# Eight-core Flamingo block: transfers, row scores, gate chain and fp8 overflow rebuilt, with filler products between the last steps

## The chip, the cores and the metric

The kernel runs on the 8 cores of one Trainium2 chip (two dies, cores 0 to 3 and 4 to 7). Each core computes 256 rows of the output by itself; no core waits for another. The time is that of the slowest core, in microseconds of the device. The engines are TensorE (PE in the profile), VectorE (DVE), ScalarE (ACT), GpSimd (POOL) and SyncE (SP, which here only issues transfers).

## What is computed

`reference` takes x (4 x 512 x 128) and a context of 154 rows per batch element, and applies four residual steps:

```python
x = x + tanh(g_xattn[0]) * L0_xattn(layernorm(x), ctx, mask)      # 16 heads of 8, masked softmax, then @ Wu + bu
x = x + tanh(g_ffn[0])   * L0_ffn(layernorm(x))                   # 8 experts, 128 -> 256 -> 128, silu, top 2 by gate
x = x + tanh(g_xattn[1]) * L1_xattn(layernorm(x), ctx)            # keys cos((ctx@Wk + bk)@Wr + br), softmax, @ V
x = x + tanh(g_ffn[1])   * L1_ffn(layernorm(x))                   # bf16, x and kernel rounded to float8_e4m3fn, @, + bias
```

In the last step values beyond the range of float8_e4m3fn become NaN, and the kernel carries that.

## The kernel before

A core holds 256 rows of x as two tiles of 128 rows (s = 0 and 1) and the whole context of its batch element. All is written out by hand in one function, `flamingo_half`: small step functions for each engine, and a dictionary `ORDER` that lists for each engine in which order they run. `name:s:k` is a step of tile s with index k; a missing number is 0. Each engine runs its list strictly in order, and waits inside a step on semaphores that the other engines raise. So a step that waits holds up all that stands behind it in its list. `settled` lets VectorE or GpSimd wait for its own last result.

The stages, for each tile:

- **Start.** SyncE issues x and mask, waits for both (the two `wait_ge` ahead of L317), and then issues rows_sb, ctxw_sb, rest_sb, w1 and w2 (both `w_sb` in the profile) and kern. ScalarE issues ctx_wk and first. TensorE warms up with 14 products of zeros (`warm`, L1052), then makes the keys (`kx`, L801), turns xn0 (`xn0_t`), makes the queries in up to two parts (`q`, L835), the values (`vx`, L809 and L812), and for the later attention `kc`, `z`, `cen` and `v1` (L821 and L822; L821 adds the bias bv1 by a product with a row of ones). VectorE makes k_st (L612) from k_hi, copies its quarters into the block-diagonal kdiag (`k_dve`, L627), and makes qst (`q`, L650).
- **Scores.** For a tile and each of four head groups, `row` (L873, L874) computes all scores with the mask, and VectorE takes the row maximum (L656); `max` turns the maxima back onto TensorE, and VectorE shifts qst by them. Then `sc` computes the transposed scores in five units, ScalarE exponentiates them (L519), and `av` (L939) multiplies by values and by ones. `attn` on VectorE normalizes, `proj` multiplies by wu0, and VectorE adds x_bu. Beside it ScalarE makes w1_hi (`w_up`, L494) and VectorE w1_lo (`w_lo`, L619) for a two-part f16 product, and GpSimd makes the mask bias, x_bu (L375) and the eight operations of the cosine arguments (`zred`, L399 to L406).
- **Experts.** norm1 (GpSimd takes the inverse root, `rstd`, L354), xn_hi and xn_lo, `gate` (L968), the top two and their weights (`pick`), `up` (L985 to L987) with Silu on ScalarE, `down` (L1003, f32), and VectorE's weighted sum. `khat` and `wqk` prepare the second attention.
- **Tail.** `x2_t`, `s1` (L1018), softmax, `p1_t` (L1024), `o1` (L1031) and x (L759), norm3, xb (L597), `xq` (L1037 turns xb; VectorE rounds to float8 in five operations, fv L772 to xq_t L607), `y1` (L1043 with the rounded values, L1045 with the overflow that GpSimd made at L411 and L412), and y_s, y_b and x (L779 to L781), which SyncE stores per tile.

## Time and profile before

| | us |
|---|---|
| median of 3 runs | 65.19 |
| the runs | 64.11, 65.19, 65.19 |
| profiled execution, its own time | 64.69 |
| its span on the slowest core (core 6) | 62.7 |
| spans of the eight cores | 59.6 to 62.7 |

The span runs from a core's first to its last instruction; the execution's time has 2.0 us more around it. All numbers of the trace below are of core 6 in that one execution, and times are counted from the span's start. The mean granted clock of TensorE was 0.901 of full speed there, 0.930 and 0.933 on cores 1 and 2. A product takes two instructions, a weight load (PEld) that overlaps the one before it, and the product (PE); an f32 product is done in two passes, so it shows twice.

### The profile page before, as it was taken

To read this page: it belongs to the slowest core of one execution; us is meant where nothing else is said; L and a number is where in the kernel's file an instruction comes from. 1 tells how busy PE (TensorE), PEld (TensorE's weight loads), DVE (VectorE), ACT (ScalarE), POOL (GpSimd) and SP (SyncE) were. 2 spreads that over 40 slices of the span, in tenths; PEclk is the share of its full clock that TensorE was granted. 3 is DMA by queue.
4 is the path that set the end of the run, shared out by engine and by line. 5 is a ranking of instruction groups with operands and counts; after the bars stand their busy time and mean duration, and the time that the engine had idled before them with its cause. 6 is when DMAs were issued, how large, how long until landed. Compare 5 with 4: busy or idle time off the path is not lost.

```text
span 62.7 us, 1443 instructions; the slowest of 8 cores (59.6 to 62.7 us)
## 1 busy us (share of the span) xinstructions
PE 49.0 (78%) x538; PEld 36.9 (59%) x538; DVE 43.7 (70%) x137; ACT 25.8 (41%) x61; POOL 19.5 (31%) x47
## 2 busy tenths in 40 slices
...
DMA packets 1592, 3.42 MB, mean 55 GB/s; under 512 B 177, under 2 KB 1330, under 8 KB 1330
## 3 DMA queue, kind: packets, MB, share of 16 engines
...
q10 hardware_dynamic: 288, 0.35, 2.1%
...
q14 instruction: 2, 0.02, 0.1%
HBM read 3.20 MB, written 0.13 MB: 53 GB/s over the span
## 4 chain that ended last, share of the span: by engine, by line
PE 52%; DVE 21%; DMA 13%; issue 4%; ACT 2%; POOL 2%; SPq 1%; DVEq 0%
PE ps L1003 10%; PE ps L939 8%; DMA mask_sb<-mask 7%; DMA ctxw_sb<-w_ctx 6%; PE ps L907 4%; PE ps L873 4%; PE ps L874 3%; PE ps L1031 3%; PE ps L912 3%; DVE kdiag L627 2%; PE ps L985 2%; PE ps L987 2%; PE ps L986 2%; POOL rstd L354 2%; DVE inv_sum L675 2%
## 5 line engine op out<-in xcount | busy, mean ns | idle before, releaser
L354 POOL TENSOR_TENSOR rstd<-var_e,half_neg 128x1 f32<-128x1 f32 (+1 forms) x7 | 4.1, 582 | 27.8 <-DVE var_e L593 27.8
L1003 PE MATMUL ps<-w_sb,h_sb 128*128 128x128 f32 x64 | 8.9, 296 | 0.0
L1003 PEld LDWEIGHTS ps<-w_sb,h_sb 128*128 128x128 f32 x64 | 8.1, 204 | 0.2
L519 ACT ACTIVATE probs<-ps 128x512 f32<-128x512 f32 x10 | 5.7, 597 | 6.0 <-PE ps L912 4.6
L656 DVE TENSOR_REDUCE neg_max<-ps 128x4 f16<-128x616 f32 x8 | 6.3, 804 | 1.7 <-PE ps L874 1.7
L544 ACT ACTIVATE h_sb<-ps 128x512 f32<-128x512 f32 x8 | 4.7, 597 | 5.9 <-PE ps L987 5.9
L725 DVE SCALAR_TENSOR_TENSOR acc<-ps,wx,acc 128x128 f32<-128x128 f32 x14 | 4.9, 349 | 1.9 <-PE ps L1003 1.5
L1052 PE MATMUL ps<-const-float32-0.0 128*128 128x512 bf16 x14 | 5.4, 567 | 0.8 <-PEq L1128 0.8
L987 PE MATMUL ps<-xn_hi,w_lo 128*128 128x128 f16 x32 | 5.9, 224 | 0.0
L985 PE MATMUL ps<-xn_hi,w_hi 128*128 128x128 f16 x32 | 5.9, 224 | 0.0
L986 PE MATMUL ps<-xn_lo,w_hi 128*128 128x128 f16 x32 | 5.9, 224 | 0.0
L873 PE MATMUL ps<-kdiag,qst 128*128 128x308 f16 x16 | 4.4, 293 | 0.5 <-DVE kdiag L627 0.4
L874 PE MATMUL ps<-bias_st,identb 128*128 128x308 bf16 x16 | 4.4, 293 | 0.0
L1052 PEld LDWEIGHTS ps<-const-float32-0.0 128*128 128x128 bf16 x14 | 1.8, 134 | 3.9 <-issue 3.7
L494 ACT ACTIVATE w_hi<-w_sb 128x512 f16<-128x512 f32 x4 | 2.4, 625 | 2.7 <-DMA w_sb<-w 2.7
L939 PE MATMUL ps<-probs,v_col 128*32 128x128 f32 x64 | 3.3, 282 | 0.0
L650 DVE SCALAR_TENSOR_TENSOR qst<-q_hi,ctx_wk_sb,ps 128x256 f16<-128x256 f16 (+1 forms) x3 | 1.7, 569 | 2.3 <-ACT q_hi L504 2.3
L1037 PE MATMUL ps<-identb,xb 128*128 128x128 bf16 x2 | 0.5, 260 | 3.5 <-DVE xb L597 3.5
L986 PEld LDWEIGHTS ps<-xn_lo,w_hi 128*128 128x128 f16 x32 | 3.2, 100 | 0.1
L985 PEld LDWEIGHTS ps<-xn_hi,w_hi 128*128 128x128 f16 x32 | 3.2, 100 | 0.0
L987 PEld LDWEIGHTS ps<-xn_hi,w_lo 128*128 128x128 f16 x32 | 3.2, 100 | 0.0
L939 PE MATMUL ps<-probs,one_col 128*32 128x128 f32 x64 | 3.2, 273 | 0.0
...
## 6 DMA issues: line engine op xcount, KB each, us to landing
...
mask_sb<-mask SPq DMA_DIRECT2D x1, 154.0 KB, 4.6
...
out<-x SPq DMA_DIRECT2D x2, 64.0 KB, 1.5
```

What stands on the lines that cost most here:

```text
L354: nc.gpsimd.tensor_tensor(rstd[:, n, t], var_e[:, n, t], half_neg[:, t], ALU.pow).then_inc(rstd_ready[s], 1)
L519: nc.scalar.activation(probs[:, s, u, :], bank(SCB + n % 2), ACT.Exp).then_inc(probs_ready, 1)
L656: nc.vector.tensor_reduce(neg_max[:, s, g, :].rearrange("p (j r) -> p j r", r=ROWS)[:, :, MROW], quarters(ROWB + 2 * (g % 2)), X, ALU.max, ...
L725: nc.vector.scalar_tensor_tensor(out=acc[:, s, e % 2, :], in0=ps[:, DOWNB[v % 2], D * (e % 2):D * (e % 2) + D], scalar=wx[:, s, e:e + 1], ...
L873: nc.tensor.matmul(o, qst[:, s, g, :], kdiag[:, g, 2 * i:2 * i + 2, :], start=True, stop=False)
L874: last = nc.tensor.matmul(o, identb[:, :], bias_st[:, s, :].unsqueeze(1).broadcast_to([P, 2, T]), start=False, stop=True)
L939: last = nc.tensor.matmul(o[r, P * part:P * part + P], v, probs[:, s, u, P * j:P * j + P], start=(u == 0 and part == 0), stop=(u == NG and ...
L985: nc.tensor.matmul(o, w1_hi[:, f, :], xn_hi[:, s, :], start=True, stop=False)
L986: nc.tensor.matmul(o, w1_hi[:, f, :], xn_lo[:, s, :], start=False, stop=False)
L987: last = nc.tensor.matmul(o, w1_lo[:, f, :], xn_hi[:, s, :], start=False, stop=True)
L1003: last = nc.tensor.matmul(ps[:, DOWNB[v % 2], D * (e % 2):D * (e % 2) + D], h_sb[:, s, 2 * e + c, :], w2_sb[:, 2 * e + c, :], start=(c == ...
L1052: nc.tensor.matmul(bank(idle), zero.broadcast_to([P, P]), zero.broadcast_to([P, 4 * P]), start=True, stop=True)
```

## The change

- The wait of SyncE and the transfer of rows are gone; bv1 comes with rest_sb as 128 equal rows. v1 is computed late on TensorE, scaled by its gate on ScalarE, and gets its bias on GpSimd.
- A `row` step multiplies rows 0 to 63 and rows 64 to 127 of qst by their own half of kdiag instead of all rows by each half.
- ScalarE makes a scaled copy w1_s beside w1_hi, and GpSimd, no longer VectorE, makes w1_lo from both.
- In `pick` the copy of the indices to f32 goes, both gate weights are one operation, and both experts are compared in one operation and weighted in another.
- Overflow of x in the last step: VectorE takes each row's largest magnitude (`peak`), GpSimd makes from it a factor per row that is NaN beyond the range (three operations on one column), and y_s is scaled by it; the second product of `y1` is gone. y_s, y_b and x are now the steps `ys`, `yb` and `x4`.
- All orders change, and six groups of `warm`, 19 products of zeros by zeros with 512 columns, stand in TensorE's order from x2_t:1 on.

```diff
-                warm:7:14 kx xn0_t kc q xn0_t:1 q:0:1 vx q:1 row z row:0:1 cen v1 max row:0:2 row:0:3 sc sc:0:1
-                row:1 av max:0:1 row:1:1 row:1:2 sc:0:2 av:0:1 row:1:3 max:1 sc:0:3 av:0:2 sc:0:4 sc:1 max:1:1
-                av:0:3 av:0:4 sc:1:1 sc:1:2 av:1 proj sc:1:3 av:1:1 sc:1:4 av:1:2 av:1:3 xn1_t av:1:4 gate up
-                up:0:1 wqk proj:1 down down:0:1 up:0:2 xn1_t:1 up:0:3 down:0:2 down:0:3 up:1 gate:1 up:1:1 x2_t
-                down:1 up:1:2 s1 up:1:3 down:1:1 down:1:2 down:1:3 p1_t o1 x2_t:1 s1:1 xq p1_t:1 o1:1 xq:1 y1
-                y1:1
+                warm:7:14 kx xn0_t vx xn0_t:1 q q:0:1 q:1 kc row cen row:0:1 z row:0:2 max row:0:3 sc sc:0:1
+                row:1 av max:0:1 row:1:1 row:1:2 sc:0:2 sc:0:3 max:1 av:0:1 row:1:3 sc:0:4 av:0:2 sc:1 max:1:1
+                sc:1:1 av:0:3 av:0:4 sc:1:2 av:1 sc:1:3 proj sc:1:4 av:1:1 av:1:2 v1 av:1:3 xn1_t av:1:4 wqk gate
+                up proj:1 up:0:1 up:0:2 down up:0:3 xn1_t:1 down:0:1 up:1 gate:1 down:0:2 down:0:3 up:1:1 up:1:2
+                x2_t down:1 s1 up:1:3 down:1:1 down:1:2 down:1:3 p1_t o1 x2_t:1 warm:7:2
+                s1:1 warm:7:3 xq p1_t:1 warm:7:2 o1:1 warm:7:3 y1 warm:7:4 xq:1 warm:7:5 y1:1
                 """),
             "vector": listed("""
-                norm0 mask xn0 k_rows q k_dve k_dve:0:1 k_dve:0:2 k_dve:0:3 q:0:1 row row:0:1 q:1 max row:0:2
-                row:0:3 row:1 max:0:1 row:1:1 w_lo row:1:2 row:1:3 max:1 w_lo:0:1 max:1:1 w_lo:0:2 attn scales
-                w_lo:0:3 proj norm1 xn1 xn1_t attn:1 gate pick proj:1 norm1:1 down xn1:1 down:0:1 w_fp8 xn1_t:1
-                down:0:2 down:0:3 gate:1 norm2 pick:1 down:1 s1 down:1:1 down:1:2 p1_t down:1:3 norm2:1 o1 norm3
-                s1:1 xn3 xq p1_t:1 o1:1 norm3:1 xn3:1 xq:1 y1 y1:1
+                norm0 mask xn0 k_rows k_dve:0:3 k_dve:0:2 k_dve q k_dve:0:1 q:0:1 row row:0:1 row:0:2 max q:1
+                row:0:3 row:1 max:0:1 row:1:1 max:1 row:1:2 row:1:3 scales max:1:1 w_fp8 attn proj norm1 xn1
+                xn1_t attn:1 gate proj:1 norm1:1 pick xn1:1 down xn1_t:1 down:0:1 gate:1 down:0:2 down:0:3 norm2
+                pick:1 down:1 s1 down:1:1 down:1:2 p1_t down:1:3 norm2:1 o1 norm3 s1:1 xn3 xq p1_t:1 o1:1 norm3:1
+                ys xn3:1 yb xq:1 x4 ys:1 yb:1 x4:1
                 """),
             "scalar": listed("""
-                wk wq xn0_t kx xn0_t:1 q kc idents q:0:1 w_up q:1 z gates cen vhi sc sc:0:1 w_up:0:1 sc:0:2
-                w_up:0:2 w_up:0:3 sc:0:3 sc:0:4 sc:1 sc:1:1 sc:1:2 sc:1:3 sc:1:4 xn1_t khat gate up up:0:1 up:0:2
-                xn1_t:1 up:0:3 up:1 gate:1 x2_t wqk up:1:1 up:1:2 up:1:3 s1 p1_t x2_t:1 s1:1 p1_t:1
+                wk wq kx xn0_t xn0_t:1 q idents vhi q:0:1 gates kc cen q:1 z w_up sc sc:0:1 w_up:0:1 w_up:0:2
+                sc:0:2 sc:0:3 sc:0:4 sc:1 sc:1:1 w_up:0:3 sc:1:2 sc:1:3 sc:1:4 khat xn1_t up v1 gate up:0:1
+                up:0:2 xn1_t:1 wqk up:0:3 up:1 gate:1 up:1:1 x2_t up:1:2 up:1:3 s1 p1_t x2_t:1 s1:1 p1_t:1
                 """),
             "gpsimd": listed("""
-                early sums norm0 w_gate bias centre x_bu bias:1 zred bias_r norm1 norm1:1 norm2 w_fp8 norm2:1
-                norm3 norm3:1 xq xq:1
+                early norm0 bias centre x_bu bias:1 sums zred bias_r w_lo w_lo:0:1 w_lo:0:2 w_lo:0:3 norm1 w_gate
+                norm1:1 w_fp8 v1 norm2 norm2:1 norm3 xq norm3:1 xq:1
...
-            sp.wait_ge(x_in, 16)
-            sp.wait_ge(mask_in, 16)
-            sp.dma_start(rows_sb[:, :], w_rows[:, :]).then_inc(rows_in, 16)
...
+            def low_up_weights(_, u):
+
+                pool.wait_ge(w1_step, u + 1)
+                c, f = slice(UF * u, UF * u + UF), slice(UF * P * u, UF * P * u + UF * P)
+                nc.gpsimd.tensor_tensor(w1_lo[:, c, :].rearrange("p c f -> p (c f)"), w1_s[:, f],
+                                        w1_hi[:, c, :].rearrange("p c f -> p (c f)"), ALU.subtract
+                                        ).then_inc(ffn_w_set, 1)
+
...
+            def row_scale(s, _):
+                pool.wait_ge(peak_set[s], 1)
+                settled(nc.gpsimd.tensor_scalar(far[:, s, 0:1], peak[:, s:s + 1], s_inv[:, 0:1], OVER_A, ALU.mult, ALU.mult))
+                settled(nc.gpsimd.tensor_scalar(far[:, s, 1:2], far[:, s, 0:1], OVER_B, 0.0, ALU.mult, ALU.mult))
+                nc.gpsimd.tensor_tensor(s_row[:, s:s + 1], far[:, s, 1:2], s_prod[:, :], ALU.add).then_inc(over_ready[s], 1)
...
-                                     ACT.Copy, scale=WS).then_inc(w1_step, 1)
+                                     ACT.Copy, scale=WS)
+                nc.scalar.activation(w1_s[:, f], w1_sb[:, f], ACT.Copy, scale=WS).then_inc(w1_step, 1)
...
-                settled(nc.vector.max_index(top_i[:, s, :], top8[:, s, :], logits[:, s, :]))
-                settled(nc.vector.tensor_copy(top_f[:, s, :], top_i[:, s, 0:2]))
+                nc.vector.max_index(top_i[:, s, :], top8[:, s, :], logits[:, s, :])
                 dve.wait_ge(th_ready[s], 1)
                 dve.wait_ge(gates_set, 2)
-                nc.vector.tensor_scalar(gw[:, s, 0:1], th[:, s:s + 1], 1.0, half_gate[:, 0:1], ALU.add, ALU.mult)
-                settled(nc.vector.tensor_scalar(gw[:, s, 1:2], th[:, s:s + 1], 1.0, half_gate[:, 1:2],
-                                                ALU.subtract, ALU.mult))
-                for k in range(2):
-                    last = nc.vector.tensor_scalar(pick[:, s, k, :], cst("iota"), top_f[:, s, k:k + 1],
-                                                   gw[:, s, k:k + 1], ALU.is_equal, ALU.mult)
-                settled(last)
-                settled(nc.vector.tensor_tensor(wx[:, s, :], pick[:, s, 0, :], pick[:, s, 1, :], ALU.add))
+                settled(nc.vector.scalar_tensor_tensor(out=gw[:, s, :], in0=half_gate[:, 2:4], scalar=th[:, s:s + 1],
+                                                       in1=half_gate[:, 0:2], op0=ALU.mult, op1=ALU.add))
+                settled(nc.vector.tensor_tensor(pick[:, s, :, :], cst("iota").unsqueeze(1).broadcast_to([P, 2, E_N]),
+                                                top_i[:, s, 0:2].unsqueeze(2).broadcast_to([P, 2, E_N]), ALU.is_equal))
+                settled(nc.vector.tensor_tensor(picked[:, s, :, :], pick[:, s, :, :],
+                                                gw[:, s, :].unsqueeze(2).broadcast_to([P, 2, E_N]), ALU.mult))
+                settled(nc.vector.tensor_tensor(wx[:, s, :], picked[:, s, 0, :], picked[:, s, 1, :], ALU.add))
...
+                dve.wait_ge(xn_ready[s], 3)
+                nc.vector.tensor_reduce(peak[:, s:s + 1], xb[:, s, :], X, ALU.max, apply_absolute_value=True
+                                        ).then_inc(peak_set[s], 1)
...
-            def y1(s, _):
+            def unscale(s, _):
                 dve.wait_ge(y1_mm[s], 1)
-                settled(nc.vector.tensor_scalar(y_s[:, s, :], ps[:, L1B[s], P:2 * P], s_prod[:, 0:1], None, ALU.mult))
-                settled(nc.vector.tensor_tensor(y_b[:, s, :], y_s[:, s, :], kbias_sb[:, :], ALU.add))
+                dve.wait_ge(over_ready[s], 1)
+                nc.vector.tensor_scalar(y_s[:, s, :], ps[:, L1B[s], P:2 * P], s_row[:, s:s + 1], None, ALU.mult
+                                        ).then_inc(y_step[s], 1)
+
+            def ffn_bias(s, _):
+                dve.wait_ge(y_step[s], 1)
+                nc.vector.tensor_tensor(y_b[:, s, :], y_s[:, s, :], kbias_sb[:, :], ALU.add).then_inc(y_step[s], 1)
+
+            def x4_rows(s, _):
...
+                pe.wait_ge(probs_ready, UNITS * ST)
                 for c in range(2):
-                    o = ps[0:TH, VB, 2 * P + D * c:2 * P + D * c + D]
-                    nc.tensor.matmul(o, ones_row[:, 0:TH], row("bv1"), start=True, stop=False)
-                    last = nc.tensor.matmul(o, ctx_sb[:, TH * c:TH * c + TH], w_c("wv1"), start=False, stop=True)
-                last.then_inc(v_mm, 1)
+                    last = nc.tensor.matmul(ps[0:TH, VB, 2 * P + D * c:2 * P + D * c + D],
+                                            ctx_sb[:, TH * c:TH * c + TH], w_c("wv1"), start=True, stop=True)
+                last.then_inc(v1_mm, 1)
...
+                half = P // 2
+                o = quarters(ROWB + 2 * (g % 2))
                 for i in range(2):
-                    o = quarters(ROWB + 2 * (g % 2))[:, 2 * i:2 * i + 2, :]
-                    nc.tensor.matmul(o, qst[:, s, g, :], kdiag[:, g, 2 * i:2 * i + 2, :], start=True, stop=False)
-                    last = nc.tensor.matmul(o, identb[:, :], bias_st[:, s, :].unsqueeze(1).broadcast_to([P, 2, T]),
+                    r = slice(half * i, half * i + half)
+                    nc.tensor.matmul(o[:, 2 * i:2 * i + 2, :], qst[r, s, g, :], kdiag[r, g, 2 * i:2 * i + 2, :],
+                                     start=True, stop=False)
+                for i in range(2):
+                    last = nc.tensor.matmul(o[:, 2 * i:2 * i + 2, :], identb[:, :],
+                                            bias_st[:, s, :].unsqueeze(1).broadcast_to([P, 2, T]),
                                             start=False, stop=True)
                 last.then_inc(row_mm[s], 1)
...
-                nc.tensor.matmul(ps[:, L1B[s], P:2 * P], xq_t[:, s, :], kern_q[:, :], start=True, stop=False)
-                pe.wait_ge(over_ready[s], 1)
-                nc.tensor.matmul(ps[:, L1B[s], P:2 * P], over[:, s, :], kern_q[:, :], start=False, stop=True
+                nc.tensor.matmul(ps[:, L1B[s], P:2 * P], xq_t[:, s, :], kern_q[:, :], start=True, stop=True
```

## Rows read from the trace of the kernel before

**Rows 1.** The page: busy us, share of the span and instructions of each engine.
```profile
PE 49.0 (78%) x538; PEld 36.9 (59%) x538; DVE 43.7 (70%) x137; ACT 25.8 (41%) x61; POOL 19.5 (31%) x47
```

**Rows 2.** Busy us of each engine by stretch: bounds, length, engines (x instructions), clock, DMA share, GB/s.
```profile
core 6: us, PE busy (x) PEld busy (x) DVE busy (x) ACT busy (x) POOL busy (x), PEclk, DMA share, GB/s
...
7.70:9.90 2.20, 0.05 (x2) 0.01 (x1) 0.86 (x1) 0.94 (x2) 0.00 (x0) 1.00 0.64 138
...
13.80:32.30 18.50, 18.17 (x289) 12.29 (x289) 13.75 (x29) 10.47 (x25) 7.45 (x14) 1.00 0.17 66
32.30:48.40 16.10, 15.91 (x178) 15.46 (x178) 13.43 (x56) 8.79 (x20) 2.38 (x5) 0.93 0.01 2
48.40:60.70 12.30, 4.59 (x21) 2.62 (x19) 9.51 (x35) 1.55 (x5) 3.38 (x7) 0.67 0.00 0
```

**Rows 3.** Timeline of the start: start, us, engine, line, operation, [idle before, releaser].
```profile
6.23 0.35 SPq L318 DMA_DIRECT2D ctxw_sb<-w_ctx  x1
...
8.75 0.86 DVE L612 SCALAR_TENSOR_TENSOR k_st<-k_hi,ctx_wk_sb,ps 128x616 f16<-128x616 f16 x1 [1.20 <-ACT k_hi L443]
...
9.89 0.53 PE L842 MATMUL ps<-ctx_wk_sb,ctxw_sb 128*128 128x154 f32 x2 [2.15 <-DMA ctxw_sb<-w_ctx]
...
11.60 0.48 DVE L650 SCALAR_TENSOR_TENSOR qst<-q_hi,ctx_wk_sb,ps 128x256 f16<-128x256 f16 x1 [1.99 <-ACT q_hi L504]
...
12.00 1.53 DVE L627 COPY kdiag<-k_st 32x616 f16<-32x616 f16 x4
```

**Rows 4.** The page, transfers: line, engine, KB, median us from issue to landing.
```profile
mask_sb<-mask SPq DMA_DIRECT2D x1, 154.0 KB, 4.6
...
kern_all<-kern SPq DMA_DIRECT2D x1, 64.0 KB, 9.7
```

**Rows 5.** Busy by stretch of half a microsecond, while the first transfers land.
```profile
4.50:5.00 0.50, 0.50 (x3) 0.16 (x2) 0.18 (x2) 0.00 (x0) 0.20 (x1) 1.00 0.02 6
```

**Rows 6.** The chain that ended last, in order of time: start, us, engine, line.
```profile
15.48 0.37 PE ps L821 x2
...
17.07 0.13 PE ps L873
```

**Rows 7.** The page, costliest groups: ScalarE's f16 half of w1.
```profile
L494 ACT ACTIVATE w_hi<-w_sb 128x512 f16<-128x512 f32 x4 | 2.4, 625 | 2.7 <-DMA w_sb<-w 2.7
```

**Rows 8.** Timeline of ScalarE behind the last exponential.
```profile
31.89 1.28 ACT L523 ACT_TABLE_LOAD   x1
```

**Rows 9.** Timeline of GpSimd in the score stage.
```profile
17.52 0.73 POOL L375 TENSOR_TENSOR x_bu<-x_sb,g_bu 128x256 f32<-128x256 f32 x1
...
22.20 0.77 POOL L404 TENSOR_TENSOR z_red<-z_arg,z_part 128x154 f32<-128x154 f32 x1
23.05 0.46 POOL L405 TENSOR_TENSOR z_red<-z_red,z_part 128x154 f32<-128x154 f32 x1
```

**Rows 10.** Timeline of the tail: tile 0 at 49.22, all else tile 1.
```profile
49.22 0.79 PE L1031 MATMUL ps<-v,p_t 77*128 77x128 f32 x4 [0.56 <-ACT p_t L558]
...
53.42 1.19 PE L1031 MATMUL ps<-v,p_t 77*128 77x128 f32 x4 [0.56 <-ACT p_t L558]
...
57.28 0.35 DVE L772 TENSOR_SCALAR fv<-ps,s_inv 128x128 f32<-128x128 bf16 x1 [0.39 <-PE ps L1037]
...
58.19 0.38 DVE L606 TENSOR_TENSOR fw<-fv,fc 128x128 f32<-128x128 f32 x1
...
58.60 0.29 DVE L607 TENSOR_TENSOR xq_t<-fw,fc 128x128 bf16<-128x128 f32 x1
...
59.71 0.34 DVE L779 TENSOR_SCALAR y_s<-ps,s_prod 128x128 bf16<-128x128 f32 x1
...
60.35 0.35 DVE L781 SCALAR_TENSOR_TENSOR x<-y_b,gates,x 128x128 f32<-128x128 bf16 x1
```

**Rows 11.** Timeline of TensorE's 14 warm-up products at the span's start.
```profile
0.76 5.41 PE L1052 MATMUL ps<-const-float32-0.0 128*128 128x512 bf16 x14 [0.76 <-PEq L1128]
```

**Rows 12.** Busy by stretch in the tail, with the granted clock behind the engines.
```profile
51.00:52.00 1.00, 0.01 (x1) 0.00 (x0) 0.96 (x4) 0.15 (x1) 0.55 (x1) 1.00 0.00 0
...
53.00:54.00 1.00, 0.58 (x3) 0.61 (x4) 0.90 (x5) 0.27 (x1) 0.00 (x0) 0.54 0.00 0
```

110 lines of the change are left out of this document (54 added, 56 removed).

## The prediction, made before the changed kernel was run

> **What bounds the kernel now.** I read the page first, for the busy shares [rows 1]: TensorE is busy for 78% of the span and VectorE for 70%, so one stage may be bound by the one and the next by the other. Next came the table by stage [rows 2]. It cuts the slowest core's span at the first `row` step (13.8), the first `gate` (32.3) and the last `down` (48.4). From 13.8 to 48.4 TensorE is busy for 34.08 of 34.6 us: there its amount of work is the time. Ahead of that is a hole (7.7 to 9.9, 0.05 us of work), and the last 12.3 us are a chain of small steps with 4.59 us of TensorE's work in it. Then I followed the hole back in the timeline [rows 3]: SyncE issues ctxw at 6.23 only, as it waits for x and mask first; it lands in time for the step `kc` at 9.89 ("idle before, released by DMA"), and `kc` stands in TensorE's order ahead of `q`. So the kdiag copies start at 12.00 and the first row product at 13.8. Meanwhile the transfer engines idle: 6 GB/s from 4.5 to 5.0 [rows 5].
>
> **The change, part by part.**
>
> *Transfers and start.* The wait of SyncE for x and mask goes, and the transfer of `rows_sb` with it. Queued behind that wait on SyncE are the transfers of ctxw, rest, both w and kern; they will be issued from about 1.6 on, 4.6 us sooner. `kc` moves behind all of `q`, and `vx` fills the hole. What is late next is the path of the keys: k_st (8.75) waited for k_hi on ScalarE, which made the copy of xn0 first. Now `kx` comes first there, so k_st can start about 0.65 sooner, at 8.1. From there VectorE has k_st 0.86, one qst 0.48 and four copies, together 1.53 [rows 3]: 2.87 us, so 11.0, and with gaps the first row product at 11.2 instead of 13.8: -2.6. Against it, first and mask now share the engines with ctxw and rest. Mask took 4.6 us to land when only x, ctx_wk and first were open beside it; kern took 9.7 with 2 MB open ahead of it [rows 4]. So the delay lies between 0 and 5.1 us. I take 0.4, near the lower end: by 4.5 nearly all of the four early transfers had moved [rows 5], and ctxw's first bytes come at 3.4 or so. Sum **-2.2**.
>
> *Row scores and v1.* A row step is four products of 308 columns at 0.13 us [rows 6]. The two with kdiag now use 64 rows each, in different halves of the array. If they run side by side, 8 steps save 0.13 each, together 1.04; if not, 0. The rows show whole-array products only, one behind the other. The Trainium skill (TensorE: Matmul & The Clock Gate, Part 3) says that products in different row groups run concurrently, and no row here shows it; by it the saving would be the whole 1.04 and my sum 0.5 lower. The two pairs of products that added bv1 through one row go: 2 x 0.37 = 0.74 [rows 6]; v1 itself moves later and costs what it did. VectorE's row maxima stay and pace the first steps, whatever TensorE saves; VectorE is also rid of its four `w_lo`. ScalarE gets four more activations like w_hi (0.625 each), two of them in one stretch between exponentials; with w1 landing sooner its q:1 no longer stands behind the wait of 2.7 us for w [rows 7]. Bounds 0 and -1.8; I take **-1.3**, the 0.74 and half of the 1.04. The table load (1.28 us [rows 8]) and `khat` move ahead of the copy xn_hi, and `wqk` ahead of `gate`: the same work, but the copy can be late by 0 to 1.28. TensorE still has av:1:4 and wqk to do meanwhile, so **+0.2**.
>
> *`w_lo` on GpSimd.* No row shows a subtraction of 128x512 there. x_bu (256 columns, 0.73) gives 1.45 for 512; z_red (154 columns) took 0.46 once and 0.77 once [rows 9], which by columns is 1.5 and 2.6. I take 1.45, as x_bu is nearest in width. Four are 5.8 us, and GpSimd does them ahead of `norm1`. In the stage before it had 7.45 us of work [rows 2], which all comes ahead of w_lo in the new order save one rstd; starting from the gates at about 12, with gaps, w_lo begins at 20 and ends at 25.8. var_e of tile 0 comes near 26.2 (it was 3.6 us later), and TensorE reaches `xn1_t` another 0.8 later than it could. So w_lo lies beside TensorE's score work: **0**; without that cover it would be up to 5.8 us.
>
> *Gate chain.* top_f and one gw go, about 0.4 us of VectorE per tile. TensorE is busy for 15.91 of the 16.1 us there [rows 2], so VectorE only waits more: **0**. w_fp8 moves from this stage into VectorE's free time in the one before (13.75 busy of 18.5 [rows 2]): **0**.
>
> *Overflow and the last steps.* On tile 1's chain VectorE gets, behind xb, the maximum `peak` and the addition `yb`, about 0.5 us where 0.39 was idle for the transpose up to fv (57.28): +0.2. GpSimd's work on fv falls away; beside it the addition fw took 0.38 [rows 10], some 0.1 over its twin of tile 0: -0.1. y_s, y_b and x of tile 0 stood between xq_t:1 (ends 58.89) and y_s:1 (59.71, and 59.80 by the chain); now only x4 (0.35) does, and y_s:1 can start near 59.4 behind a single product: -0.4. Sum **-0.3**.
>
> *Fillers.* Nineteen products of 512 columns. Fourteen of this form took 5.41 us at the kernel's start [rows 11], 0.39 each, which is near 512 columns at 1.2 GHz; at 2.4 GHz it would be about 0.21. The gaps they go into, from the tail's timeline: 0.5 us ahead of s1:1, 0.75 ahead of o1:1, 2.3 between o1:1 and xq:1, 1.8 ahead of y1:1. At 0.21 the groups of 2, 2, 3 + 4 and 5 need 0.42, 0.42, 1.5 and 1.05: hidden but for **+0.1** at s1:1. What they are to keep: the granted clock was 1.00 (2.4 GHz) from 51 to 52, where TensorE was busy for 0.01 us, and 0.54 and falling to 0.50 (1.2 GHz) from 53 to 54 [rows 12]. The four products of o1:1 then took 1.19 us against 0.79 for tile 0 [rows 10], and xq and y1 some 0.05 more each. Held clock: -0.4 - 0.1 = **-0.5**.
>
> *Sum:* -2.2 - 1.3 + 0.2 - 0.3 + 0.1 - 0.5 = -4.0. The profiled execution took 64.69 (the span 62.7 and 2.0 around it), so 60.7 us. The three runs shown go from 64.11 to 65.19; their median is 0.5 above this execution, and the result may be off by as much for that alone.
>
> **Rivals.**
> 1. *The transfers collide.* First and mask land 2 us later, being served beside ctxw, rest and w. The start gains 0.6 instead of 2.2: 62.3. For it: kern's 9.7 us with others open. Against it: kern stood at the end of the queue, mask stands ahead of the new ones.
> 2. *The fillers cost.* The clock falls anyway (0.5 lost), and at 0.39 a group outlasts its gap: +0.35 at s1:1, +0.1 at o1:1, +0.7 ahead of xq:1 (seven and y1, 3.0 in 2.3), +0.3 at y1:1. 60.7 + 0.5 + 1.35 = 62.6. Against it: they double TensorE's work in a tail that had 4.59 us [rows 2].
> 3. *The score stage gives nothing*, because VectorE's maxima and ScalarE pace it: 62.0. Against it: TensorE's 18.17 of 18.5 us [rows 2].
> 4. *On the other side: GpSimd is late.* The four w_lo stand ahead of norm1; rstd, xn, gate and all that follows wait for them. It costs something from 1.75 us each (5.8 and 1.2 of cover, by four). At 2.6 it is 10.4 - 7.0 = 3.4, so 64.1; above 2.75 each the kernel is slower than before, above 3.2 by more than 2%. To get there both bounds must meet: the dear row's rate, and a contention like that between z_red's two rows, where the dear one ran beside a VectorE operation with two inputs from SBUF. 0.77/0.46 on my 1.45 gives 2.4 each: 63.3. The Trainium skill (GPSIMD Engine Reference, Key points) says that GpSimd contends with such VectorE instructions; the two z_red rows agree. Against it: x_bu, the widest, was cheap beside a row maximum, and w_lo itself leaves VectorE.
>
> **How the numbers follow.** The forecast as summed: 0.50, its own range 59.6 to 61.8 (row halves side by side or not, landing at 0 or 0.8 late, the two places of the clock). Rival 1: 0.14, rival 2: 0.14, rival 3: 0.08, rival 4: 0.14. About 2% is what a measurement of this kernel can tell from no change; by the median the limits are 63.9 and 66.5. Faster: 0.50 and rivals 1 to 3, less 0.06 for two of them together, and 0.05 of rival 4: 0.85. Within 2%: 0.10. Slower: 0.05, all of it rival 4. The range 59.3 to 63.4 takes in the bounds of the forecast and rivals 1 to 3, and leaves out most of rival 4 and a few in a hundred below.
>
> **What would show it.** In the profile after: the first row product near 11.6, and no hole of over 1 us behind `kx`; mask used by 6.3; `gate`'s first product near 29.3, behind wqk; w_lo on GpSimd at 1.3 to 1.6 us, and norm1's rstd starting as soon as var_e is there; a granted clock of 1.00 to the last product, with o1:1 as long as o1; y_s of tile 1 within 0.6 us after xq_t:1. I am wrong if the row products start after 12.5 (transfers), if norm1's rstd starts right behind a w_lo (rival 4), or if steps of the tail start right behind a filler although their input was long there (rival 2).

## The result, and the profile after

The changed kernel takes 59.42 us (median of six runs, 59.26 to 60.85) against 65.19 (64.11 to 65.83): a ratio of 0.921, with a 95% interval from 0.909 to 0.933. The forecast was 60.7 in a range of 59.3 to 63.4, so sign and size hold. The profiled executions differ by 5.4 us (64.69 and 59.33): 5.2 of it in the span (62.7 and 57.5), 0.2 outside. In the one of before, cores 6 and 7 had a lower clock behind the score stage (0.93 in [rows 2]) and took 16.9 and 16.6 us from gate to o1, where the six cores at 1.00 took 16.0, so core 2, on the other die, is the fairer row to compare with in the stages behind.

The page of the changed kernel: engines, and the granted clock in tenths over the span.

```profile
PE 50.1 (87%) x551; PEld 35.0 (61%) x551; DVE 40.8 (71%) x129; ACT 28.3 (49%) x65; POOL 24.5 (43%) x54
...
PEclk9999999999999999999999999999999999999997
```

TensorE is busy for 87% of a shorter span (78% in [rows 1]); 5.0 of its 50.1 us are the 19 products of zeros. The clock holds to the last slice. The table by stage of core 4, the slowest, has the columns of [rows 2]. Its third stretch ends at the first o1, where that of [rows 2] ends 0.8 sooner, at the last down:

```profile
8.20:11.80 3.60, 3.55 (x32) 3.41 (x32) 2.85 (x8) 2.13 (x11) 1.12 (x2) 1.00 0.96 325
11.80:30.30 18.50, 18.30 (x291) 11.29 (x291) 13.60 (x30) 13.41 (x28) 12.54 (x22) 1.00 0.13 44
30.30:45.30 15.00, 14.40 (x176) 13.80 (x174) 11.56 (x48) 8.33 (x19) 3.59 (x7) 1.00 0.02 4
45.30:55.60 10.30, 7.24 (x36) 3.48 (x36) 8.86 (x35) 1.17 (x4) 3.02 (x9) 1.00 0.02 6
```

The same view of before on core 2, behind its score stage:

```profile
32.70:48.80 16.10, 15.34 (x179) 14.60 (x179) 14.09 (x58) 9.15 (x21) 2.38 (x5) 1.00 0.01 2
48.80:59.80 11.00, 3.70 (x19) 2.07 (x19) 8.78 (x34) 1.17 (x4) 3.38 (x7) 0.71 0.00 1
```

So the time went like this (us, all rows with the same cuts; "last x" is the end of x of tile 1):

| | first row product | row to gate | gate to o1 | o1 to last x | last x |
|---|---|---|---|---|---|
| before, core 6 (slowest) | 13.79 | 18.56 | 16.87 | 11.48 | 60.70 |
| before, core 2 | 14.16 | 18.58 | 16.04 | 11.00 | 59.78 |
| after, core 4 (slowest) | 11.79 | 18.48 | 15.04 | 10.27 | 55.58 |

The first row product comes 2.0 to 2.4 us sooner. Row to gate looks unchanged, but holds `wqk` now (0.63: it starts at 29.64, gate at 30.27), which stood behind gate before. Between core 2 and core 4 the last x moved by 4.2 us. Core 6 ended 0.9 behind core 2: it lost 1.3 in the last two stages, at its lower clock, and had started 0.4 sooner.

Start, score stage and tail in the timeline of after (core 4):

```profile
6.60 0.32 DVE L642 TENSOR_SCALAR kept<-mask_sb 128x308 bf16<-128x308 int32 x1 [1.72 <-DMA mask_sb<-mask]
8.36 0.84 DVE L629 SCALAR_TENSOR_TENSOR k_st<-k_hi,ctx_wk_sb,ps 128x616 f16<-128x616 f16 x1
...
21.83 0.74 DVE L678 TENSOR_TENSOR s_prod<-rest_sb 128x1 f32<-128x1 f32 x1
23.35 0.23 DVE L620 TENSOR_SCALAR fe<-fv 128x128 int32<-128x128 int32 x1
24.91 1.16 POOL L378 TENSOR_TENSOR w_lo<-w_s,w_hi 128x512 f16<-128x512 f32 x1 [2.35 <-ACT w_s L512]
27.49 0.57 POOL L350 TENSOR_TENSOR rstd<-var_e,half_neg 128x1 f32<-128x1 f32 x1 [1.43 <-DVE var_e L610]
...
49.41 0.68 PE L1052 MATMUL ps<-v,p_t 77*128 77x128 f32 x4
52.35 0.23 PE L1058 MATMUL ps<-identb,xb 128*128 128x128 bf16 x1 [0.68 <-DVE xb L614]
52.66 0.34 DVE L781 TENSOR_SCALAR fv<-ps,s_inv 128x128 f32<-128x128 bf16 x1
53.89 0.29 DVE L624 TENSOR_TENSOR xq_t<-fw,fc 128x128 bf16<-128x128 f32 x1
54.33 0.22 PE L1064 MATMUL ps<-kern_q,xq_t 128*128 128x128 bf16 x1 [0.66 <-DVE xq_t L624]
54.58 0.35 DVE L788 TENSOR_SCALAR y_s<-ps,s_row 128x128 bf16<-128x128 f32 x1
55.23 0.35 DVE L797 SCALAR_TENSOR_TENSOR x<-y_b,gates,x 128x128 f32<-128x128 bf16 x1
```

The mask is used at 6.60, k_st starts at 8.36. The last w_lo ends at 26.07; norm1's rstd waits 1.43 for var_e, not for it. o1:1 takes 0.68 (1.19 in [rows 10]), and steps released by VectorE's xb and xq_t start as these end, not behind a filler. y_s:1 starts 0.40 after xq_t:1 ends. The page has the filler form (with the 14 of the start), the split of w1, and the mask:

```profile
L1071 PE MATMUL ps<-const-float32-0.0 128*128 128x512 bf16 x33 | 10.6, 466 | 0.8 <-PEq L1146 0.8
...
L378 POOL TENSOR_TENSOR w_lo<-w_s,w_hi 128x512 f16<-128x512 f32 x4 | 4.6, 1160 | 2.4 <-ACT w_s L512 2.4
...
mask_sb<-mask SPq DMA_DIRECT2D x1, 154.0 KB, 5.4
```

### The profile page after: what moved, and what is told of

It reads as the page before. It is cut to its first block, busy times and chain, and to the rows that moved or that the text cites. A ratio compares the mean times of both kernels' runs of the same rounds, so it can differ in the third digit from the quotient of the medians.

```text
span 57.5 us, 1477 instructions; the slowest of 8 cores (56.3 to 57.5 us)
## 1 busy us (share of the span) xinstructions
PE 50.1 (87%) x551; PEld 35.0 (61%) x551; DVE 40.8 (71%) x129; ACT 28.3 (49%) x65; POOL 24.5 (43%) x54
## 4 chain that ended last, share of the span: by engine, by line
PE 65%; DVE 17%; DMA 9%; issue 3%; POOL 1%; SPq 1%; DVEq 0%
PE ps L1023 13%; DMA mask_sb<-mask 9%; PE ps L959 9%; PE ps L927 5%; PE ps L893 4%; PE ps L1005 3%; PE ps L1006 3%; PE ps L932 3%; PE ps L850 3%; PE ps L1007 3%; PE ps L890 3%; PE ps L968 2%; DVE stats L604 2%; PE ps L828 1%; DVE neg_max L665 1%
## 5 line engine op out<-in xcount | busy, mean ns | idle before, releaser
L1071 PE MATMUL ps<-const-float32-0.0 128*128 128x512 bf16 x33 | 10.6, 466 | 0.8 <-PEq L1146 0.8
L1023 PE MATMUL ps<-w_sb,h_sb 128*128 128x128 f32 x64 | 8.4, 279 | 0.0
L1023 PEld LDWEIGHTS ps<-w_sb,h_sb 128*128 128x128 f32 x64 | 7.6, 192 | 0.2 <-issue 0.2
L1071 PEld LDWEIGHTS ps<-const-float32-0.0 128*128 128x128 bf16 x33 | 3.6, 115 | 5.0 <-issue 4.0
L378 POOL TENSOR_TENSOR w_lo<-w_s,w_hi 128x512 f16<-128x512 f32 x4 | 4.6, 1160 | 2.4 <-ACT w_s L512 2.4
L893 PE MATMUL ps<-bias_st,identb 128*128 128x308 bf16 x16 | 3.5, 298 | 0.0
L927 PE MATMUL ps<-identb,bias_st 128*128 128x512 bf16 x8 | 3.1, 384 | 0.2 <-DVE qst L673 0.2
L932 PE MATMUL ps<-qst,kdiag 128*128 128x128 f16 x32 | 3.1, 219 | 0.0
L932 PEld LDWEIGHTS ps<-qst,kdiag 128*128 128x128 f16 x32 | 2.5, 98 | 1.0
```

The costliest lines, as they stand in the source:

```text
L893: last = nc.tensor.matmul(o[:, 2 * i:2 * i + 2, :], identb[:, :], bias_st[:, s, :].unsqueeze(1).broadcast_to([P, 2, T]), start=False, stop ...
L927: nc.tensor.matmul(o.rearrange("p (a q) -> p a q", q=P), masks, identb[:, :].unsqueeze(1).broadcast_to([P, HG, P]), start=True, stop=False ...
L932: last = nc.tensor.matmul(o[:, P * j:P * j + P], kdiag[:, u, j, 0:T0], qst[:, s, u, :], start=False, stop=(j == HG - 1), skip_group_check= ...
L1023: last = nc.tensor.matmul(ps[:, DOWNB[v % 2], D * (e % 2):D * (e % 2) + D], h_sb[:, s, 2 * e + c, :], w2_sb[:, 2 * e + c, :], start=(c == ...
L1071: nc.tensor.matmul(bank(idle), zero.broadcast_to([P, P]), zero.broadcast_to([P, 4 * P]), start=True, stop=True)
```

## The experiments

Below, "after" and "before" are the two kernels; a run of a variant is compared with after's 59.4. Stage lengths are given as in the table above, over all eight cores. After was not run again beside the variants. Its stage lengths come back within 0.02 us on nearly every core of a variant that leaves the stage alone, while the first row product of the slowest core lies anywhere from 11.7 to 13.4. So the stage lengths carry the argument; a total that differs by 0.3 us or less doesn't.

### The start: the waits and the order

**before_nowait**: before, without SyncE's two waits.

```diff
-            sp.wait_ge(x_in, 16)
-            sp.wait_ge(mask_in, 16)
```

> The kernel before with only SyncE's two waits (x, mask) taken out; all orders as they were. Theory A (formed after wait_back, which lost only about 0.5 us: the hole is filled either by an earlier ctxw or by an order that does not need it, and the two are substitutes): ctxw lands near 8.2, kc no longer holds q up, and the first row product moves from a median of 12.6 over the cores (11.0 to 14.2) to about 11.6; the kernel gains 0.8 to 1.6 us. Theory B (the order alone was worth something, earlier transfers nothing): within 0.4 us of the kernel before.

62.06 us (61.85 to 62.35), ratio to before 0.970 [0.964, 0.977]: 2.0 us, above the 0.8 to 1.6 expected (the interval reaches down to 1.5). The row products start at 11.3 to 12.3 (median 11.8), and row to gate is 18.2 on all cores, where before has 18.6 to 20.0. So the waits cost in both places.

**wait_back**: after, with the two waits again ahead of ctxw.

```diff
             sp.dma_start(mask_sb[:, :, :].rearrange("p s t -> p (s t)"), mask[:, :]).then_inc(mask_in, 16)
+            sp.wait_ge(x_in, 16)
+            sp.wait_ge(mask_in, 16)
```

> The changed kernel with SyncE's wait for x and mask put back ahead of ctxw. Theory (the earlier transfers are what the start gains from): ctxw lands near 10, rest near 11.3, w near 15.5; kc, cen and the gates come late, ScalarE stands on w1 ahead of the first exponential, and the kernel loses 1.5 to 2.5 us: 61 to 61.8. Rival (the start gained from the order alone: kc behind q, vx in the hole, k_hi first): the first row product is at 11.5 or earlier, since mask and first land sooner without the other transfers, and the kernel is within 0.5 us of the changed one.

60.0 us (59.9 to 60.3), 0.6 above after: nearer to the rival. The row products start as early as in after or earlier (10.7 to 11.8, median 11.1); mask lands at 4.7 to 5.9 on the cores here and at 4.4 to 6.6 in after. What is lost is in row to gate (18.5 to 20.0): ScalarE's first w_hi waits for w, 2.7 us on the slowest core.

**before_order**: before, with a part of the start's order of after: on TensorE and GpSimd, and kx first and kc later on ScalarE.

```diff
-                warm:7:14 kx xn0_t kc q xn0_t:1 q:0:1 vx q:1 row z ...
+                warm:7:14 kx xn0_t vx xn0_t:1 q q:0:1 q:1 kc row z ...
-                wk wq xn0_t kx xn0_t:1 q kc idents q:0:1 w_up q:1 ...
+                wk wq kx xn0_t xn0_t:1 q idents q:0:1 kc w_up q:1 ...
```

(GpSimd's w_gate behind its mask bias, too. VectorE's order is that of before, and ScalarE still makes w_hi, `w_up`, ahead of q:1; in after q:1 comes first. What was expected says that vx keeps its place; in the run it moved ahead of q as in after.)

> The kernel before with its waits, and only the start's order changed: kc behind all of q and vx in its old place on TensorE, kx first and kc later on ScalarE, w_gate (which waits for rest) behind the mask bias on GpSimd. Theory A (substitutes): the first row product comes near 11.5 in the median and the kernel gains 0.8 to 1.6 us, as with the waits out. Theory B (only the transfers matter): the first row product stays beyond 12.5.

64.83 us (64.67 to 65.09), ratio to before 1.015 [1.010, 1.021]: slower, although the row products start at 11.1 to 12.0. ScalarE, slowest core (3):

```profile
15.20 0.63 ACT L494 ACTIVATE w_hi<-w_sb 128x512 f16<-128x512 f32 x1 [3.96 <-DMA w_sb<-w]
15.74 0.58 ACT L504 ACTIVATE q_hi<-ps 128x512 f16<-128x512 f32 x1
```

q:1 stands in ScalarE's order behind w_hi, and w, still behind the two waits, lands at 15.2. ScalarE stands for 3.96 us, q_hi of tile 1 comes at 15.74, and row to gate grows to 19.1 to 22.0. So the two parts are largely substitutes for the first row product (each alone brings it to about 12), but only the earlier transfers bring w in time as well. This part of the order moves the wait from ctxw to w. The whole new order, which has q:1 ahead of w_hi, pays less for the same waits (wait_back, 0.6), and no run has it alone in the kernel before.

**vx_first**: after, with `vx` ahead of `xn0_t`.

```diff
-                warm:7:14 kx xn0_t vx xn0_t:1 q q:0:1 q:1 kc row ...
+                warm:7:14 kx vx xn0_t xn0_t:1 q q:0:1 q:1 kc row ...
```

> The changed kernel with the step vx ahead of xn0_t in TensorE's order. In the profile after TensorE stands idle from 7.40 to 8.25 for xn of tile 0, which waits for mask; vx (8.39 to 9.6) needs only first, landed by 6.75. Theory (the first row product waits for q, and q for vx): q starts 0.4 us sooner, the first row product comes at 11.4 instead of 11.8, and the kernel gains 0.3 to 0.4 us: 59.0. Rival (VectorE's keys and qst pace it, or the time is given back in the score stage): first row product at 11.7 or later and within 0.1 us of the changed kernel.

59.23 us (59.18 to 59.29); row products at 10.3 to 11.7, median 11.2 against 11.4. At most 0.2, though TensorE stood idle from 7.4 to 8.2 in after: part of the idle time is now ahead of q, where TensorE waits 0.35 for ScalarE's copy xn_t (core 1).

### The score stage

**row_whole**: after, with the two kdiag products over all 128 rows.

```diff
-                    r = slice(half * i, half * i + half)
-                    nc.tensor.matmul(o[:, 2 * i:2 * i + 2, :], qst[r, s, g, :], kdiag[r, g, 2 * i:2 * i + 2, :],
+                    nc.tensor.matmul(o[:, 2 * i:2 * i + 2, :], qst[:, s, g, :], kdiag[:, g, 2 * i:2 * i + 2, :],
```

> The changed kernel with whole-array row products (all 128 rows of qst by each half of kdiag) instead of two of 64 rows each. Theory (read from the profile after: a row step took 0.51 us to its successor, as before): no change, within 0.15 us of the changed kernel. Rival (the halves ran side by side and saved time that the profile's ends hide): 0.5 to 1.0 us slower.

59.71 us (59.54 to 60.72). In the profiled execution (59.81) a late start on core 2 (12.4) accounts for the excess over after; of the others no trace tells. Row to gate is 18.2 to 18.3 on all cores, where after has 18.5: in this stage whole products are 0.1 to 0.3 us better, not worse. TensorE and its weight loads at the first row step, after (core 4):

```profile
12.03 0.11 PEld L893 LDWEIGHTS ps<-bias_st,identb 128*128 128x128 bf16 x2
...
11.79 0.31 PE L890 MATMUL ps<-kdiag,qst 64*128 64x308 f16 x2
12.03 0.43 PE L893 MATMUL ps<-bias_st,identb 128*128 128x308 bf16 x2
12.30 0.38 PE L869 MATMUL ps<-centre,rest_sb 128*128 128x128 f32 x2
12.62 0.30 PE L890 MATMUL ps<-kdiag,qst 64*128 64x308 f16 x2
```

and in row_whole (core 2):

```profile
12.55 0.23 PEld L892 LDWEIGHTS ps<-bias_st,identb 128*128 128x128 bf16 x2
...
12.42 0.42 PE L889 MATMUL ps<-kdiag,qst 128*128 128x308 f16 x2
12.68 0.42 PE L892 MATMUL ps<-bias_st,identb 128*128 128x308 bf16 x2
12.94 0.38 PE L869 MATMUL ps<-centre,rest_sb 128*128 128x128 f32 x2
13.16 0.43 PE L889 MATMUL ps<-kdiag,qst 128*128 128x308 f16 x2
```

The two halves do run side by side: together they take 0.31, the whole ones 0.42. But the weights of the next product are loaded 0.13 ahead of it in row_whole (12.55 for 12.68), and only as it starts in after (12.03 for 12.03). A step is 0.51 against 0.52, and the pair that follows starts 0.32 behind the `cen` product instead of 0.22. The Trainium skill (TensorE: Matmul & The Clock Gate, Part 3) says that products in different row groups run concurrently; the trace agrees, the pair took 0.31. Its Part 2 (Step-by-step: what each phase is for) says that a weight load is pulled ahead where its row groups don't conflict with the products under way, or where it goes to the background buffer; the loads at 12.03 and 12.55 are in line with a load held back by products in half of the rows each. No run here tells that cause from another.

**wlo_vector**: after, with w_lo back on VectorE in one operation each (w1·scale − w_hi), without ScalarE's w_s.

```diff
-                nc.scalar.activation(w1_s[:, f], w1_sb[:, f], ACT.Copy, scale=WS).then_inc(w1_step, 1)
+                nc.vector.scalar_tensor_tensor(out=w1_lo[...], in0=w1_sb[:, f], scalar=WS, in1=w1_hi[...],
+                                               op0=ALU.mult, op1=ALU.subtract).then_inc(ffn_w_set, 1)
-                ... bias_r w_lo w_lo:0:1 w_lo:0:2 w_lo:0:3 norm1 w_gate      (gpsimd)
+                ... bias_r norm1 w_gate
+                ... row:1:1 w_lo max:1 row:1:2 row:1:3 w_lo:0:1 scales max:1:1 w_fp8 w_lo:0:2 attn w_lo:0:3 proj ...    (vector)
```

> The changed kernel with w_lo back on VectorE (one operation from w1_sb and w1_hi, 0.68 us each, between the row maxima), and without ScalarE's four copies w1_s. Theory (the move takes 2.7 us from VectorE, which paces the row steps, and pays with GpSimd and ScalarE time that is free): with it back, maxima and shifts of tile 1 come later, TensorE waits for them, and the stretch from the first row product to gate grows from 18.5 by 0.3 to 0.8 us: 59.6 to 60.1. Rival (VectorE had 4.9 us free in that stretch, so the move hid nothing): within 0.2 us of the changed kernel.

60.36 us (60.24 to 60.49): 1.0 above after. Row to gate is 19.1 on every core, 0.6 longer; the other 0.4 lies outside the cores' spans (2.2 to 2.3 us beside the slowest span in its four runs, 1.8 in after's), and no row shows what it is. Of the four operations, 0.68 each, the one right ahead of inv_sum (24.26 to 24.94 on core 2) is that long again: inv_sum starts at 24.86 instead of 24.41 with a row product 0.15 sooner, and TensorE waits 0.60 for att_t. So in this order four on VectorE are dearer than four of 1.16 on GpSimd; with that one placed elsewhere they might not be, which no run shows.

**wlo_twice**: after, with each w_lo done twice on GpSimd (the extra one into a buffer of its own).

```diff
+                nc.gpsimd.tensor_tensor(w1_lo2[...], w1_s[:, f], w1_hi[...], ALU.subtract)
                 nc.gpsimd.tensor_tensor(w1_lo[...], w1_s[:, f], w1_hi[...], ALU.subtract)
```

> The changed kernel with each w_lo on GpSimd done twice, the first time into a spare tile. In the profile after one took 1.16 us, three ended at 22.6, the fourth waited for ScalarE until 24.91 and ended at 26.07, and var_e of tile 0 came at 27.4. Theory (w_lo lies beside the score work, with 1.3 us to spare): the eight end near 28.5 to 28.8, so norm1's rstd starts 1.1 to 1.3 us late; TensorE reaches xn1_t only at 28.8 and absorbs about 0.4 of it: 0.5 to 1.0 us slower than the changed kernel, 59.9 to 60.3. Rival (there is more cover than it seems): within 0.2 us. Second rival (the order is brittle and the lateness is paid twice): over 1.5 us slower.

65.65 us (65.32 to 66.10): 6.2 above after, where 0.5 to 1.0 was expected; it is on the side of the second rival, but not by its mechanism. Row to gate is 23.7 to 24.8. Eight w_lo stand back to back on GpSimd, from 19.12 to 28.15 on core 1. VectorE beside them, GpSimd's last, and TensorE behind:

```profile
21.07 0.81 DVE L668 TENSOR_REDUCE neg_max<-ps 128x4 f16<-128x616 f32 x1 [0.18 <-PE ps L896]
...
23.75 1.09 DVE L623 TENSOR_SCALAR fe<-fv 128x128 int32<-128x128 int32 x1
24.87 1.08 DVE L624 TENSOR_SCALAR fc<-fe 128x128 f32<-128x128 f32 x1
25.98 1.14 DVE L626 TENSOR_TENSOR fw<-fv,fc 128x128 f32<-128x128 f32 x1
27.16 1.12 DVE L627 TENSOR_TENSOR kern_r<-fw,fc 128x128 bf16<-128x128 f32 x1
28.21 0.94 DVE L687 RECIPROCAL inv_sum<-ps 128x128 f32<-128x128 f32 x1
...
26.95 1.20 POOL L381 TENSOR_TENSOR w_lo<-w_s,w_hi 128x512 f16<-128x512 f32 x1
31.59 0.57 POOL L351 TENSOR_TENSOR rstd<-var_e,half_neg 128x1 f32<-128x1 f32 x1 [3.45 <-DVE var_e L613]
...
29.63 0.77 PE L971 MATMUL ps<-rest_sb,att_t 128*128 128x128 f32 x2 [3.83 <-DVE att_t L688]
```

rstd did not wait for GpSimd even here. Instead w_fp8's last four operations, which take 0.23 to 0.29 in after, took 1.08 to 1.14, as long as one operation of GpSimd, and each ended within 0.15 us behind the end of one. inv_sum, behind them in VectorE's order, came 3.8 us late; TensorE stood, and from 29 to 31 its granted clock was 0.50. The rest of the 6.2 falls behind this wait. Operations that read PSUM kept their time: the row maximum at 21.07, beside a w_lo, took 0.81, and so did those of after; inv_sum took 0.95 beside the last w_lo in after and 0.94 here, where it starts behind the last one. In after, w_fp8 falls into the 2.35 us in which GpSimd waits for w_s; only s_prod (0.74 at 21.83) is caught. The Trainium skill (GPSIMD Engine Reference, Key points) says that GpSimd contends with VectorE instructions that have two inputs in SBUF or use a 2-port mode; fe and fc, with one input, took 1.09 and 1.08, so if the page's rule is the cause, it is by the second clause. No run tells the clauses apart.

**best**: row_whole and vx_first together.

> The changed kernel with whole-array row products and with vx ahead of xn0_t. row_whole made the stretch from the first row product to gate 18.25 instead of 18.5 us in the median of the cores, vx_first moved the first row product from 11.4 to 11.2. Theory (both gains lie on TensorE's path and add): the stretch is 18.25 again, the first row product at 11.2, and the kernel takes 58.9 to 59.1, 0.3 to 0.4 under the changed one. Rival (the slowest core's landing of mask decides, and differs from run to run by more): 59.3 with no difference that can be told.

59.02 us (58.92 to 59.21), the lowest median of all, 0.3 to 0.4 below after's as expected. But its ratio to before is 0.923 [0.919, 0.927], and after's is 0.921, so the two can't be told apart. Row to gate is 18.3 to 18.4, 0.1 shorter than in after instead of the 0.25 expected, and the first row product comes at 11.8 on the slowest core as in after: the stages show a gain of 0.1.

### The feed-forward stage

**pick_before**: after, with the gate chain of before (top_f, two gw, picks with a gate each).

```diff
+                settled(nc.vector.tensor_copy(top_f[:, s, :], top_i[:, s, 0:2]))
-                settled(nc.vector.scalar_tensor_tensor(out=gw[:, s, :], in0=half_gate[:, 2:4], ...))
+                nc.vector.tensor_scalar(gw[:, s, 0:1], th[:, s:s + 1], 1.0, half_gate[:, 0:1], ALU.add, ALU.mult)
+                settled(nc.vector.tensor_scalar(gw[:, s, 1:2], ...))
```

> The changed kernel with the gate chain of before (index copy to f32, two gate weights, two comparisons). The stretch from gate to o1 fell from 16.05 us on the cores at full clock to 15.05, of which wqk's move out of it explains 0.63. Theory (the other 0.4 is the shorter gate chain, as the first down's sums wait for wx): the stretch is 15.2 to 15.5 and the kernel 0.2 to 0.4 us slower than the changed one. Rival, as predicted (it ends in a VectorE that waits for products anyway): stretch 15.05, no change.

60.17 us (60.08 to 60.21), 0.75 above after and more than the 0.2 to 0.4 expected; gate to o1 is 15.65 on all cores instead of 15.05. VectorE and TensorE in pick_before (core 6, gate at 30.43):

```profile
33.86 0.48 DVE L725 TENSOR_SCALAR pick<-ctx_wk_sb,top_f,gw 128x8 f32<-128x8 f32 x2
34.59 0.53 DVE L615 TENSOR_SCALAR xn<-x,mv,rstd 128x128 f32<-128x128 f32 x1
...
35.17 0.33 PE L985 MATMUL ps<-first_sb,xn 128*128 128x128 f32 x1 [0.39 <-DVE xn L615]
```

and in after (core 4, gate at 30.27):

```profile
33.87 0.35 DVE L614 TENSOR_SCALAR xn<-x,mv,rstd 128x128 f32<-128x128 f32 x1
...
34.46 0.28 PE L982 MATMUL ps<-first_sb,xn 128*128 128x128 f32 x1
```

From gate, xn of tile 1 starts 4.16 us later in the one and 3.60 in the other, and its transpose 4.74 and 4.19. xn stands behind `pick` on VectorE, and TensorE waits for xn; 0.55 of the 0.60 is there.

### The tail

**y_behind**: after, with ys and yb of tile 0 behind VectorE's xq:1.

```diff
-                ys xn3:1 yb xq:1 x4 ys:1 yb:1 x4:1
+                xn3:1 xq:1 ys yb x4 ys:1 yb:1 x4:1
```

> The changed kernel with VectorE's ys and yb of tile 0 put back behind the rounding of tile 1 (xq:1), ahead of x4. Theory (as predicted): y_s, y_b and x of tile 0, 0.9 us, stand again between xq_t:1 and y_s:1 where y1:1's product needs about 0.45; peak and the rest unchanged; yb's 0.2 us ahead of fv goes. Tail from o1 to the last x grows from 10.2 to 10.5 to 10.6: 0.3 to 0.4 us slower. Rival: no change, as the product and its wait took that time anyway.

59.98 us (59.83 to 61.17); o1 to last x is 10.65 on all cores, 0.4 longer, as expected.

**no_fill**: after, with the 19 fillers taken out of TensorE's order.

```diff
-                x2_t down:1 s1 ... o1 x2_t:1 warm:7:2
-                s1:1 warm:7:3 xq p1_t:1 warm:7:2 o1:1 warm:7:3 y1 warm:7:4 xq:1 warm:7:5 y1:1
+                x2_t down:1 s1 ... o1 x2_t:1
+                s1:1 xq p1_t:1 o1:1 y1 xq:1 y1:1
```

> The changed kernel without its six groups of filler products in the tail. Theory (the fillers hold TensorE's clock and hide in its gaps): the granted clock falls from 1.00 to 0.50 some 4 to 6 us before the end, the four products of o1:1 take about 1.1 to 1.2 us instead of 0.68, and the kernel is 0.4 to 0.6 us slower than the changed one, near 59.9. Rival (the fillers are worth nothing, as the clock hardly touches a chain of VectorE's steps): within 0.15 us of the changed kernel's 59.3. Second rival (they cost): faster than it, 59.1 or less, with s1:1 and o1:1 starting sooner after their input.

60.95 us (60.15 to 61.80), in the middle 1.5 above after, the two fastest runs (60.15, 60.41) 0.7 to 1.0, where 0.4 to 0.6 was expected. The clock falls on every core, but not at the same place. Stretches of 2 us (columns as in [rows 2]), core 0 and then core 2:

```profile
46.00:48.00 2.00, 0.60 (x3) 0.37 (x3) 1.83 (x8) 0.59 (x3) 1.03 (x2) 0.81 0.00 0
48.00:50.00 2.00, 1.44 (x6) 0.98 (x7) 1.66 (x7) 0.47 (x3) 0.72 (x3) 0.50 0.00 0
...
46.00:48.00 2.00, 0.79 (x4) 0.31 (x3) 1.85 (x8) 0.52 (x2) 0.81 (x2) 1.00 0.00 0
48.00:50.00 2.00, 0.90 (x5) 0.62 (x5) 1.71 (x7) 0.38 (x1) 0.40 (x2) 0.84 0.00 0
50.00:52.00 2.00, 0.29 (x1) 0.10 (x1) 1.51 (x8) 0.00 (x0) 0.71 (x2) 0.50 0.00 0
```

Where it has fallen before the products of o1:1 (cores 0, 1, 6, 7), o1 to last x is 11.1; where it falls behind their start (2 to 5), 10.3 to 10.5; with fillers 10.3. So the held clock gives 0.1 to 0.9 us, and the slowest core sets the time. One core also started late in this profile (row products at 13.3), which is not the fillers' doing and adds to the median.

**fill_double**: after, with every group of fillers in the tail doubled (38).

```diff
-                ... x2_t:1 warm:7:2 s1:1 warm:7:3 xq p1_t:1 warm:7:2 o1:1 warm:7:3 y1 warm:7:4 xq:1 warm:7:5 y1:1
+                ... x2_t:1 warm:7:4 s1:1 warm:7:6 xq p1_t:1 warm:7:4 o1:1 warm:7:6 y1 warm:7:8 xq:1 warm:7:10 y1:1
```

> The changed kernel with each group of fillers doubled (4, 6, 4, 6, 8, 10 products instead of 2, 3, 2, 3, 4, 5). Theory (a filler is free while its group is shorter than the gap, and delays the next step by the rest): at 0.213 us each the groups need 0.85 ahead of s1:1 (gap 0.5), 0.85 ahead of o1:1 (gap 0.75), 3.0 ahead of xq:1 (gap 2.3) and 2.13 ahead of y1:1 (gap 1.95): 0.35 + 0.1 + 0.9 + 0.2 = 1.5 us slower, tail 11.7 instead of 10.2, with the clock at 1.00 throughout. Rival (a waiting step is not held up by products of another bank): no change.

62.31 us (60.52 to 62.39). o1 to last x is 11.5 on all cores: +1.2, at a clock of 1.00 (1.5 was expected). The rest of the median is one core whose row products started at 13.4; the run of 60.52 is 1.1 above after. With groups of 0.85 to 2.1 us instead of 0.42 to 1.05, the fillers outlast their gaps.

## Why the prediction was right, and where its steps missed

| term | predicted | measured |
|---|---|---|
| transfers and start | −2.2 | −2.4 (14.16 to 11.79; from core 6's 13.79, −2.0) |
| row scores, v1, order ahead of gate | −1.1 | −0.7 (18.58 to 18.48 less wqk's 0.63) |
| w_lo on GpSimd, w_fp8 moved | 0 | no wait for it; in the −0.7 (wlo_vector) |
| gate chain | 0 | −0.4 (16.04 less wqk's 0.63 to 15.04) |
| last steps, fillers and clock | −0.7 | −0.7 (11.00 to 10.27) |

The measured column goes from core 2 of before to core 4 of after and adds up to −4.2. Of the last row, y_behind gives 0.4 to the place of y_s and y_b, and no_fill 0.1 to 0.9 by core to the clock.

*Transfers and start: held.* The mask takes 0.8 longer to land than before (5.4 and 4.6), where 0.4 was taken, and k_st starts at 8.36 rather than 8.1. The prediction read too much from [rows 5]: on the same core the transfers went on behind that row, and mask landed at 5.80.

```profile
5.00:5.50 0.50, 0.50 (x3) 0.23 (x2) 0.00 (x0) 0.00 (x0) 0.50 (x1) 1.00 0.36 129
```

The start was priced as one sum; the runs show a part of how it divides. The earlier transfers are worth 2.0 in the kernel before and 0.6 on top of the new order. What the whole order is worth alone is not shown: before_order, which costs 1.5%, keeps w_hi ahead of q:1.

*Row scores: the step that failed.* Half of 1.04 was booked for the row halves. They do run side by side, but the gain is gone again at the next weight load: row_whole is 0.1 to 0.3 shorter without them. TensorE's own sum agrees: 18.30 less 0.63 is 17.67 us of work against 18.17, about the 0.74 of v1's bias products less 0.25. And some 0.3 of the −0.7 is not this term's: with w in time, before's stage is 18.23 (before_nowait). Gate came at 30.27, not 29.3; by the prediction's own sum, with wqk ahead of gate, it would have been 29.6. The observable of wqk ahead of it and the +0.2 for late ScalarE work could not be told apart from this.

*w_lo: held, for the price and the cover named.* 1.16 each, against 1.45 taken. The gain of the move was left without a price of its own: with w_lo on VectorE row to gate is 19.1, so without the move the stage would not have become shorter. Rival 4 had the right resource and the wrong place: it let norm1 wait behind w_lo, and no run showed that, not even with twice the work. What GpSimd's work did is stretch VectorE's SBUF operations (wlo_twice); in after w_fp8 falls into a gap of GpSimd, and with the gap filled it was caught. That is luck: the prediction moved w_fp8 as free time of VectorE and did not ask what GpSimd does beside it. Rival 3, that the stage gives nothing, did not come about, though wlo_vector shows that VectorE's order ahead of inv_sum does bind.

*Gate chain: the other step that failed.* "VectorE only waits more" rested on TensorE being busy for 15.91 of 16.1 us. The slack it saw is that of the order before, and the change has another order. In before TensorE took up xn of tile 1 (L962) 0.14 after its last product, on core 2 at clock 1.00:

```profile
37.58 0.35 DVE L597 TENSOR_SCALAR xn<-x,mv,rstd 128x128 f32<-128x128 f32 x1
...
37.62 0.22 PE L987 MATMUL ps<-xn_hi,w_lo 128*128 128x128 f16 x1
37.98 0.33 PE L962 MATMUL ps<-first_sb,xn 128*128 128x128 f32 x1
...
48.77 0.68 PE L1031 MATMUL ps<-v,p_t 77*128 77x128 f32 x4 [0.56 <-ACT p_t L558]
```

and also 0.14 on core 6, so its lower clock covered nothing. (That core 2 shows only 15.34 of 16.10 comes from the wait of 0.56 for p_t, which core 6 has as well [rows 10], but behind the last down, where [rows 2] ends its stretch.) A shorter chain could gain little there. In the new order, with wqk gone from the stage, TensorE reaches this transpose 4.19 behind gate instead of 5.25. The old chain then makes it wait 0.39 and the stage 0.6 longer (pick_before), while the new one keeps ahead. Of the stage's 1.0, wqk's move is 0.63; the 0.4 left is what the new order and the shorter chain give together, and the order with the old chain would have lost 0.2. That this miss made up for that of the row halves is luck.

*Last steps and fillers: held.* y_s:1 starts 0.40 after xq_t:1, and fv 0.36 after xb:1, with peak and y_b between them at no cost, since it waits for the transpose anyway. x2_t:1, xq:1 and y1:1 start on their inputs, so rival 2 is out, and fill_double shows where it begins. Rival 1 gave 62.3 for a mask 2 us late; it was 0.8 late. The group of three fillers between s1:1 and xq stands in no term of the sum; o1 to last x became as short as forecast, so it cost nothing that shows.

The forecast time was 1.3 us too long, though the sum of −4.0 meets the 4.2 us between core 2 and core 4. It started from core 6 of before, which ended 0.9 behind core 2, and the time outside the span fell by 0.2, which no row explains.
